# Gated cross-attention and fake-quantised FFN: long-run layouts, loads sent in steps, ones copied by DMA, the first batch's x normalised on two engines

**Profile.** How to read it: one execution, slowest core, us unless ns; L and a number is a source line. 1 busy time by engine, 2 the same in 40 slices (tenths; PEclk the granted TensorE clock), 3 DMA queues, 4 the chain that set the end, 5 groups by cost and what they waited for, 6 DMA issues and landing times. The chain is left out here.

```text
span 591.9 us, 18085 instructions
## 1 busy us (share of the span) xinstructions
PE 561.2 (95%) x6581; PEld 262.7 (44%) x6586; DVE 532.5 (90%) x688; ACT 445.9 (75%) x873; POOL 248.8 (42%) x370
## 2 busy tenths in 40 slices
PE   7989999999999999999999999999999999888985
PEld 4555665233344444444444444444444433433363
DVE  4799999999999999999999899899899885799988
ACT  2666776277787897897897897897797762887694
POOL 8599999701311335552223224214215211555400
PEclk9999999999999999999999999999999999999998
DMA  8869864432222212221221231122121000000035
GB/s 276 277 197 307 256 225 159 134 89 88 70 60 71 89 57 63 78 75 54 76 85 54 57 101 57 54 85 76 54 77 34 2 1 1 2 1 1 0 107 178
DMA packets 37190, 55.18 MB, mean 93 GB/s; under 512 B 5408, under 2 KB 28576, under 8 KB 37152
## 3 DMA queue, kind: packets, MB, share of 16 engines
q1 hardware_dynamic: 37152, 54.68, 29.4%
HBM read 37.62 MB, written 16.78 MB: 92 GB/s over the span
## 5 line engine op out<-in xcount | busy, mean ns | idle before, releaser
L925 ACT ACTIVATE prob<-st_ps 128x512 f32<-128x512 f32 x512 | 281.0, 598 | 61.2 <-PE st_ps L783 54.1
L783 PE MATMUL st_ps<-q,k 98*32 98x512 bf16 x2048 | 178.7, 380 | 1.9 <-ACT prob L925 1.9
L985 DVE TENSOR_REDUCE negm<-xT_ps 128x2 f32<-128x1024 f32 x128 | 154.5, 1207 | 7.3 <-PE xT_ps L341 6.8
L985 DVE TENSOR_REDUCE negm<-v_ps 128x2 f32<-128x1024 f32 x128 | 154.3, 1206 | 3.9 <-PE v_ps L341 3.9
L807 PE MATMUL pv_ps<-prob,v_u 128*32 128x512 f32 x1024 | 132.7, 592 | 0.6 <-ACT prob L925 0.3
L783 PEld LDWEIGHTS st_ps<-q,k 98*32 98x32 bf16 x2048 | 57.4, 95 | 90.5 <-ACT prob L925 32.8
L1177 POOL TENSOR_TENSOR msplit<-negm,onesf 128x16 bf16<-128x16 f32 x32 | 7.1, 222 | 205.9 <-DVE negm L985 205.9
L341 PE MATMUL xT_ps<-k,q 96*32 96x512 bf16 x1024 | 78.6, 379 | 1.1 <-DVE negm L985 1.0
L341 PE MATMUL v_ps<-k,q 96*32 96x512 bf16 x1024 | 78.2, 380 | 1.3 <-DVE negm L985 0.9
L341 PEld LDWEIGHTS xT_ps<-k,q 96*32 96x32 bf16 x1024 | 27.3, 96 | 36.3 <-issue 13.2
L807 PEld LDWEIGHTS pv_ps<-prob,v_u 128*32 128x32 f32 x1024 | 31.4, 110 | 26.7 <-issue 2.8
(11 more groups left out here) (155 smaller groups left out, 796.2 us busy)
## 6 DMA issues: line engine op xcount, KB each, us to landing
qk_parts<-parts SPq DMA_DIRECT2D x32, 384.0 KB, 3.1
k<-qk_parts SPq DMA_DIRECT2D x32, 192.0 KB
q<-qk_parts SPq DMA_DIRECT2D x32, 192.0 KB
ctx<-in_ctxT SPq DMA_DIRECT2D x8, 512.0 KB, 4.5
X<-in_x SPq DMA_DIRECT2D x8, 512.0 KB, 8.7
k<-qk_parts SPq DMA_DIRECT2D x32, 128.0 KB
q<-qk_parts SPq DMA_DIRECT2D x32, 128.0 KB
out<-X SPq DMA_DIRECT2D x7, 512.0 KB, 3.0
```

What stands on the lines that cost most here:

```text
L783: last = nc.tensor.matmul(score_bank(i)[lo:lo + COLS, :], k6[g][:, h, kt * P + lo:kt * P + lo + COLS], q6[g][:, h, :], start=True, stop=True)
L925: nc.scalar.activation(prob[kt % 2][:, h, :], score_bank(HPU * kt + h)[:], ACT.Exp, scale=SCALE).then_inc(exp_done, 1)
L985: nc.vector.tensor_reduce(negm[g % 2][:, lo:lo + 2], pair[:], op=ALU.max, axis=AX.X, negate=True).then_inc(mx_read, 1)
```

**Old kernel.**

| | before |
|---|---|
| median of 3 runs | 593.89 us |
| profiled execution, its own time | 593.83 us |
| span of the profile | 591.9 us |
| TensorE (PE) busy | 561.2 us, 95% |
| VectorE (DVE) busy | 532.5 us, 90% |
| ScalarE (ACT) busy | 445.9 us, 75% |
| GpSimd (POOL) busy | 248.8 us, 42% |
| DMA in 0 to 14.8 us of the span | 275 GB/s, engines 82% busy |
| DMA in 43.4 to 57 us of the span | 306 GB/s, engines 95% busy |
| granted TensorE clock, 0 to 14.8 us | 1.00 |

**Task.**

```python
# B = 8 batches of S = 512 tokens, D = 256, 16 heads of 16; FFN inner width 704; float32
q = rope(layernorm(x) @ Wq.T + bq); k = rope(ctx @ Wk.T + bk); v = ctx @ Wv.T + bv
out = softmax(q @ k.T * 16 ** -0.5) @ v @ Wo.T + bo              # per head
x = x + tanh(g_xattn) * out
xq = fake_quant(layernorm(x), clip_x)                            # one scale for the whole tensor
h = fake_quant(silu(xq @ wq_gate.T) * (xq @ wq_up.T), clip_down) # weights fake-quantised by row
return x + tanh(g_ffn) * (h @ wq_down.T)
```

**Change tried.** The host lays x, ctx, wq, wk and wv out by partition, so that what a partition receives of one load is one run in DRAM (x and ctx 4 KB instead of 1 KB and 2 KB; the weights 2 KB instead of 1 KB), and the output is laid out by partition too and put back in order on the host. SP sends wk, ctx, x and wv of the start, holds the next loads until ctx of batch 0 has arrived, and those behind them until x of batch 0 has; x of batches 5 to 7 is loaded in the loop, and each batch of x has a semaphore of its own. The ones in `k6` come by four transfers from a tile of ones instead of four GpSimd fills. In the first batch ACT normalises two tiles of x and DVE the other two, and TensorE runs four filler matmuls between v and the turn.

```diff
--- before.py
+++ after.py
@@ -234,10 +234,8 @@
         wobv_ready = sem("wobv_ready")
         wobv_kept = sem("wobv_kept")
         bias_in = sem("bias_in")
-        x0_in = sem("x0_in")
-        x1_in = sem("x1_in")
-        x2_in = sem("x2_in")
-        x_in = sem("x_in")
+        x_in = [sem(f"x_in{b}") for b in range(B)]
+        k_ones = sem("k_ones")
         k_in = sem("k_in")
         v_in = sem("v_in")
         q_in = sem("q_in")
@@ -343,22 +341,18 @@
             last.then_inc(mx_ready, 1)
 
         CONSTS = 5
-        START, END_A, PROLOGUE, TO_PROJECT, TO_FFN, TO_SCALE, TO_DOWN, TO_CLIP = 8, 2, 2, 10, 24, 9, 17, 10
+        START, END_A, PROLOGUE, TO_PROJECT, TO_FFN, TO_SCALE, TO_DOWN, TO_CLIP, TO_TURN = 8, 2, 2, 10, 24, 9, 17, 10, 4
 
         with nc.Block() as block:
             @block.sync
             def _(sp):
-                ctx_v = a["ctxT"].rearrange("(c p) t -> p c t", p=P)
-                x_v = a["x"].rearrange("(t p) d -> p t d", p=P)
-
-                def load_x(b, arrived):
-                    tiles = bass.ds(TPB * b, TPB)
-                    sp.dma_start(X[:, tiles, :], x_v[:, tiles, :]).then_inc(arrived, DMA)
+                def load_x(b):
+                    sp.dma_start(X[:, TPB * b:TPB * (b + 1), :], a["x"][b]).then_inc(x_in[b], DMA)
 
                 def load_ctx(b):
                     if b >= 2:
                         sp.wait_ge(v_ready, 2 * (b - 1))
-                    sp.dma_start(ctx[b % 2][:], ctx_v[:, :, b * S:(b + 1) * S]).then_inc(ctx_in[b % 2], DMA)
+                    sp.dma_start(ctx[b % 2][:], a["ctxT"][b]).then_inc(ctx_in[b % 2], DMA)
 
                 wd_v = a["w_down"].rearrange("(c p) n -> p c n", p=P)
                 late = [(wf[:, 0:NI, :], a["w_gate"][0:NI * P, :].rearrange("(c p) n -> p c n", p=P)),
@@ -385,6 +379,8 @@
                     if b + 2 < B:
                         load_ctx(b + 2)
                     store(sp, b - 1, 3)
+                    if b + 4 < B:
+                        load_x(b + 4)
                     if b > 1:
                         load_late(4 * (b - 2), 4 * (b - 1))
                     if b == 3:
@@ -393,22 +389,28 @@
                     if b in UNITS:
                         load_unit(sp, 0, UNITS[b][0], (UNITS[b][1],))
 
-                sp.dma_start(wk[:], a["wkT"].rearrange("(c p) n -> p c n", p=P)).then_inc(k_in, DMA)
+                sp.dma_start(wk[:], a["wkT"]).then_inc(k_in, DMA)
                 load_ctx(0)
-                load_x(0, x0_in)
+                load_x(0)
+                sp.dma_start(wv[:], a["wvT"]).then_inc(v_in, DMA)
+                sp.wait_ge(ctx_in[0], DMA)
                 sp.dma_start(bias[:], a["bkq"]).then_inc(bias_in, DMA)
                 sp.dma_start(cs[:], a["rope"]).then_inc(bias_in, DMA)
-                sp.dma_start(wv[:], a["wvT"].rearrange("(c p) n -> p c n", p=P)).then_inc(v_in, DMA)
-                sp.dma_start(wq[:], a["wqT"].rearrange("(c p) n -> p c n", p=P)).then_inc(q_in, DMA)
-                load_x(1, x1_in)
+                sp.dma_start(wq[:], a["wqT"]).then_inc(q_in, DMA)
+                sp.wait_ge(x_in[0], DMA)
+                load_x(1)
+                load_ctx(1)
+                load_x(2)
                 sp.dma_start(gates[:], a["gates"].partition_broadcast(P)).then_inc(gate_in, DMA)
-                load_ctx(1)
-                load_x(2, x2_in)
-                for b in range(3, B):
-                    load_x(b, x_in)
+                load_x(3)
+                load_x(4)
                 load_ctx(2)
+                sp.wait_ge(filler_ready, 1)
+                for g in range(UPB):
+                    sp.dma_start(k6[g][ROWS:ROWS + MROWS, :, :].rearrange("r h (q p) -> r (h q) p", p=P), filler[0:MROWS * HPU * TPB, :]).then_inc(k_ones, DMA)
                 for b in range(1, B):
                     body(b)
+                sp.wait_ge(k_ones, UPB * DMA)
 
             @block.tensor
             def _(pe):
@@ -450,6 +452,7 @@
 
                     if is_first(b):
                         project_v()
+                        stay_busy(q_ps[:, 0, :], TO_TURN, filler)
                         turn_x()
                     else:
                         turn_x()
@@ -490,7 +493,7 @@
 
                     act.wait_ge(shift_ready, b + 1)
                     wait_if(act, xT_ready, KC * b)
-                    for t in range(TPB):
+                    for t in range(2 if is_first(b) else TPB):
                         T = TPB * b + t
                         nc.scalar.activation(xn[:, t, :], X[:, bass.ds(T, 1), :].rearrange("p o d -> p (o d)"), ACT.Identity,
                                              bias=shift[:, t:t + 1], scale=x_rstd[:, t:t + 1]).then_inc(xn_ready, 1)
@@ -536,14 +539,17 @@
                 def statistics(b, ts):
 
                     if 0 in ts:
-                        if b < 3:
-                            dve.wait_ge((x0_in, x1_in, x2_in)[b], DMA)
-                        else:
-                            dve.wait_ge(x_in, DMA * (B - 3))
+                        dve.wait_ge(x_in[b], DMA)
                         if b >= 2:
                             dve.wait_ge(moments_ready, b - 1)
                     for t in ts:
                         nc.vector.bn_stats(x_stats[:, b % 2, t, :], X[:, TPB * b + t, :]).then_inc(x_stats_ready, 1)
+
+                def normalise_first():
+
+                    dve.wait_ge(x_spread_step, 3)
+                    for t in range(2, TPB):
+                        nc.vector.tensor_scalar(xn[:, t, :], X[:, t, :], moments[:, 0, t, 0:1], x_rstd[:, t:t + 1], ALU.subtract, ALU.mult).then_inc(xn_ready, 1)
 
                 def x_moments(b):
 
@@ -570,6 +576,8 @@
                             x_moments(b + 2)
                     for i in (0, 1):
                         rope(dve, b, i)
+                        if b == 0 and i == 0:
+                            normalise_first()
                     if b == 0:
                         statistics(1, range(TPB))
                         x_moments(1)
@@ -621,11 +629,7 @@
                     nc.gpsimd.affine_select(out=m[:], in_=m[:], compare_op=ALU.not_equal, fill=1.0, base=0,
                                             pattern=[[-1, P]], channel_multiplier=1).then_inc(const_ready, 1)
                 pool.wait_ge(const_ready, CONSTS)
-                for g in range(UPB):
-                    last = nc.gpsimd.memset(k6[g][ROWS:ROWS + MROWS, :, :], 1.0)
-                last.then_inc(const_ready, 1)
                 pool.wait_ge(ln_const_ready, len(LN_CONST))
-                pool.wait_ge(const_ready, CONSTS + 1)
                 scale_and_shift(0)
                 pool.wait_ge(shift_ready, 1)
                 for b in range(B):
@@ -1645,7 +1649,7 @@
 
             @block.sync
             def _(sp):
-                out_v = out_dram.rearrange("(t p) d -> p t d", p=P)
+                out_v = out_dram
 
                 def send(t0, t1, ready):
                     sp.wait_ge(out_ready, ready)
@@ -1672,6 +1676,12 @@
     return w.reshape(KC, 2, HPU, HD, *w.shape[1:]).swapaxes(1, 2).reshape(w.shape)
 
 
+def by_partition(w, tiles):
+
+    w = np.asarray(w)
+    return w.reshape(-1, tiles, P, w.shape[-1]).swapaxes(1, 2)
+
+
 def rope_table():
 
     inv = (np.float32(1.0) / np.power(np.float32(10000.0), np.arange(0, HD, 2, dtype=np.float32) / np.float32(HD))).astype(np.float32)
@@ -1686,9 +1696,9 @@
     from concourse.bass_utils import run_bass_kernel_spmd
 
     flat = {
-        "x": np.asarray(x).reshape(B * S, D), "ctxT": np.asarray(ctx_1024).reshape(B * S, D).T,
+        "x": by_partition(x, TPB), "ctxT": by_partition(np.asarray(ctx_1024).reshape(B, S, D).swapaxes(1, 2), KC),
         "gates": np.concatenate([np.asarray(v) for v in (g_xattn, g_ffn, L0_ffn_clip_x, L0_ffn_clip_down)]),
-        "wqT": halves(L0_xattn_Wq).T, "wkT": halves(L0_xattn_Wk).T, "wvT": np.asarray(L0_xattn_Wv).T,
+        "wqT": by_partition(halves(L0_xattn_Wq).T, KC)[0], "wkT": by_partition(halves(L0_xattn_Wk).T, KC)[0], "wvT": by_partition(np.asarray(L0_xattn_Wv).T, KC)[0],
         "woT": paired(np.asarray(L0_xattn_Wo).T), "bkq": np.concatenate([halves(L0_xattn_bk), halves(L0_xattn_bq)]).reshape(4, P).T,
         "bv_col": paired(np.asarray(L0_xattn_bv)).reshape(KC, P).T, "bo": L0_xattn_bo,
         "w_gate": L0_ffn_w_gate, "w_up": L0_ffn_w_up, "w_down": L0_ffn_w_down, "rope": rope_table(),
@@ -1700,7 +1710,7 @@
         arrays[f"in_{name}"] = value
         aps[name] = nc.dram_tensor(f"in_{name}", value.shape, mybir.dt.from_np(value.dtype), kind="ExternalInput").ap()
     scratch = nc.dram_tensor("qk_parts", (B, 2, 3, 2, UPB, HD // 2, HPU, S), BF16, kind="Internal").ap()
-    out = nc.dram_tensor("out", (B * S, D), F32, kind="ExternalOutput").ap()
+    out = nc.dram_tensor("out", (P, NT, D), F32, kind="ExternalOutput").ap()
     build(nc, aps, scratch, out)
     r = run_bass_kernel_spmd(nc, [arrays], core_ids=[0])
-    return r.results[0]["out"].reshape(B, S, D)
```

(1 more changed line is left out.)

**Estimate beforehand.** The prediction took the start to be bound by TensorE's 1.69 us wait for wv, then xn, and later DVE's 1.40 us wait for all of x; 1.1 + 1.4 + 0.3 = 2.8 us gave 591.1 us, range 589.5 to 593.0.

**Effect.** About level: a run takes 0.38% less time than it did.

The kernel after takes 592.15 us (median of 8 runs, 591.12 to 592.74), the kernel before 594.39 us in the runs beside it (8 runs, 593.28 to 595.73): a ratio of 0.9962, 95% interval 0.9951 to 0.9973, or 2.2 us less. The profiled execution of after took 591.61 us and its span is 589.7 us, against 593.83 and 591.9. The granted TensorE clock is 1.00 throughout the first 20 us of both traces, TensorE is busy for 561.8 us (561.2 before) and DVE for 534.1 us (532.5), so on these two engines no work went away, waits did. GpSimd is busy for 241.7 us instead of 248.8, since its 7.04 us of filling ones went to transfers.

A forecast was written before the change was run, and what follows sets the result against it.

The forecast's parts named there:

- The start gives 1.1 us by the first q: Start, batch 0: TensorE's 1.69 us wait for wv goes, less about 0.85 us of fillers; ACT's copies no longer meet; 1.1 us.
- With two tiles on each engine xn is no longer last: Before the first turn: ACT's work on xn falls from four tiles to two, DVE does two, and xn is no longer last.
- Four fillers cost about 0.85 us: TensorE between v and the first turn: four bf16 fillers, at most 0.45 us each, about 0.85 us in all at half that.
- The wait for all of x is worth 1.4 us: DVE before batch 3's statistics: its 1.40 us wait for all of x goes with a semaphore per batch, gaining 1.4 us.
- The loop carries both gains: Loop after the start: it goes at the other engines' pace, so 1.1 and 1.4 us are carried and attention starts sooner.
- The ones by GpSimd cost nearly nothing: Start: the ones that GpSimd fills cost nearly nothing, since it still waits 0.92 us for the moments.
- Longer runs may bring 0.3 us: ctx's arrival and the last store: longer runs may bring 0.3 us, an estimate without a row.

**Why the prediction was right in time and sign, and where its steps missed.**

The prediction gave 591.1 us, 2.8 us less than 593.89, with 589.5 to 593.0 as its range; measured were 592.15 us, 2.2 us less than the 594.39 us of the kernel before in the runs beside it, with a ratio of 0.9962 (0.9951 to 0.9973). The main cause of the gain is that DVE no longer waits 1.40 us for x of all the batches 3 to 7, which had shared one semaphore: from its rotation of q of batch 0 to its rotation of the next k it takes 6.35 us instead of 7.54, which is 1.19 of the 1.89 us by which attention starts sooner (102.54 instead of 104.43 us). The rest is the start, by which DVE rotates that q 0.68 us sooner (18.80 instead of 19.48 us). The last store lands 0.2 us sooner after its issue.

Two parts of the change make all of it, as far as the runs show: with only the long-run layouts and one semaphore for each batch of x attention started at 102.48 us. The long-run layouts alone brought it to 103.09 us, with 0.77 us by the rotation of q and 0.62 from there to the next k. Everything but the layouts brought it to 103.20 us, with 0.02 us by the rotation of q and 1.19 from there on. The two, 1.34 and 1.23 us, add up to more than 1.89, since both shorten the same wait for all of x. The most visible wait of the start, TensorE's 1.69 us for wv, was gone in the kernel with everything but the layouts too, and there DVE rotated q no sooner, as it waited 1.26 us for the rotation table and then took its two tiles of x. These shares come from one trace each, and the same loads landed up to 0.7 us apart between executions. The medians can't tell the kernels apart as finely: the ratio to before was 0.9974 (0.9965 to 0.9984) with the semaphores alone, 0.9962 (0.9948 to 0.9976) with the layouts alone, 0.9962 (0.9941 to 0.9983) with everything but the layouts, and 0.9944 (0.9925 to 0.9963) with layouts and semaphores.

- *The start gives 1.1 us by the first q: the wait of 1.69 us for wv less 0.85 us of fillers, and ACT's two copies no longer meeting.* Near for TensorE, with 1.28 us (q from 14.49 instead of 15.77 us), though ACT's copies gave 0.03 us of it (1.41 instead of 1.44 us from the turn to q). It was wrong as a term of the sum: what counts is DVE's rotation of that q, and it came only 0.68 us sooner, at 18.80 instead of 19.48 us. DVE had become the later engine, by its new wait of 0.89 us for the rotation table and by the two tiles of x, 1.68 us, set ahead of the rest of its work. With these tiles given back to ACT the rotation came at 18.17 us, with DVE waiting 1.04 us for TensorE. Even the 0.68 us did not come from what the prediction named alone: with the order, the halves and the fillers, but the short runs of before, it was 0.02 us.
- *With two tiles on each engine xn is no longer last.* Missed. The turn waited 0.41 us for DVE's half. ACT alone would have had four tiles ready at almost the same time, 10.98 + 2.08 = 13.06 us against 12.93.
- *Four fillers cost about 0.85 us.* They took 1.03 us and cost nothing, as the turn came 0.41 us behind them, for xn, which DVE finished at 12.93 us.
- *The wait for all of x is worth 1.4 us.* The mechanism was right: the wait is gone, and with the semaphores alone too. The size was 1.19 us, from 7.54 to 6.35 us between the rotation of q and that of the next k: DVE's sum of q's second half, which the wait had set apart from GpSimd's work, took 1.01 us in its new place and 0.68 us in the old, which is more than the 0.21 us that are missing.
- *The loop carries both gains.* Right: 1.87 us at k's rotation of batch 1, 1.90 at the turn of batch 3, 1.89 at attention.
- *The ones by GpSimd cost nearly nothing.* True of the kernel before, where GpSimd waited 0.92 us for the moments. Not of a kernel whose x lands a microsecond sooner: with the layouts and semaphores but GpSimd's fills kept, it began 0.70 us after the moments were done. That did not reach the end, as attention began no later.
- *Longer runs may bring 0.3 us.* Mis-sized, and this is the step that was weakest. The 0.3 us had no row behind them. By the trace the long runs bring 1.34 us at attention when alone, since x lands at 7.20 instead of 8.33 us, wv 0.81 us sooner, and all of x holds DVE for 0.79 instead of 1.40 us. The prediction had put these waits down to order and semaphores alone. That its sum came near is in part luck: the layouts made the gain of the start that the order had been credited with, and the semaphores took the rest of the wait that the layouts only shorten. The last store's part was 0.2 us.

The Trainium skill, DMA: Bandwidth & Descriptors, section Specifications, gives a minimum of 512 B per transfer for line rate. The traces do not agree that this is enough: from 15 to 20 us the loads of the kernel before, in runs of 1 and 2 KB, moved 356 GB/s, and with nothing but the longer runs of 2 and 4 KB they moved 419 GB/s, with the DMA engines busy for all of the stretch in both.

Open stays whether holding the loads apart does anything by itself. With bias and the rotation table sent right behind wv, not held until ctx had landed, attention started 0.4 us sooner (102.14 us), in one trace, and loads of the same order landed up to 0.7 us apart between executions. In each of the three traces in which DVE takes two tiles of x, it rotates q 8.87 us after the table has let it begin on k, so a table that comes sooner is passed on in full there.

**What to carry to other kernels.**

Ask of every wait at the start which of two things it is made of: bytes in the queue (layout, run length) or the order and the semaphores in front of them; either can shorten it, so their gains do not add, and one is tried alone before the second is built. When one engine's share of a head start is counted, carry it on to the next hand-over: here TensorE won 1.28 us and DVE passed on 0.68. And a short piece of work given to a second engine is only a gain if that engine is neither late nor in another's way.

**What the runs showed of the hardware that I had not expected.**

**DVE's second tile stood still while GpSimd worked.** The two tiles that DVE normalises are the same instruction on the same shape. The answer on that line of the kernel after, durations as min/median/max in ns:

```profile
L552 DVE TENSOR_SCALAR xn<-X,moments,x_rstd x2: 404/882/1361, 11.3 to 11.6; 128x256 f32<-128x256 f32 x2
```

The first took 0.40 us, the second 1.36. GpSimd's tensor_tensor began at 11.48 us and ran to 12.78; DVE's second tile ended at 12.93. In the kernel with all but the layouts GpSimd ran to 13.44 us and DVE ended at 13.58; with the rotation table sent right behind wv it was 12.33 and 12.48. DVE ends 0.14 to 0.15 us behind GpSimd each time. The Trainium skill, SBUF — State Buffer, section Who interferes with whom, has VectorE in its two-port modes and GpSimd contend for one port pair, with the second to issue blocked until the first is done; the three traces agree with that. That this instruction runs in such a mode no run here shows, and none was made for it alone.

**TensorE's clock fell after the gap ahead of v.** In the kernel before with one semaphore for each batch of x TensorE idled for 1.95 us, the granted clock was still 1.00 when v began at 10.73 us, 0.51 from 11 to 13 us, which is the level of 1.2 GHz, and the sixteen matmuls of v took 5.41 us; in the trace of before the gap was 1.69 us, the clock stayed at 1.00 and they took 3.72. The wait of 1.95 us was thus followed by 1.69 us more of v; that is one execution, and the slowest of its ten. The change has no such gap between k and v, and fillers stand in the next one. How much of the spread of before, 593.28 to 595.73 us, comes from this was not traced.
